# Inverse softmax sums by DMA, a transposed fold of the weights, and moved row sums in a fused attention and expert layer

## Chip, cores and metric

One core of a Trainium2 chip runs the whole layer in fp32. The metric is the device time of one execution in microseconds.

## What is computed

16 batches of 512 tokens and 128 features go through attention and a layer of experts; each adds a normalized result to its input:

```python
q = _lora_proj(x, Wq, qA, qB).reshape(b, s, NQ, HD).transpose(0, 2, 1, 3)
...
attn = jax.nn.softmax(jnp.einsum('bhqd,bhkd->bhqk', q, k) * ATTN_SCALE, axis=-1)
out = jnp.einsum('bhqk,bhkd->bhqd', attn, v)
...
probs = jax.nn.softmax(xf @ router_w + router_b, axis=-1)
tw, ti = jax.lax.top_k(probs, K)
tw = tw / jnp.sum(tw, axis=-1, keepdims=True)
...
h = jax.nn.silu(xf @ W1 + B1) @ W2 + B2
...
x = x + _layernorm(_L0_attn_ref(_layernorm(x, axis=-1), ...), axis=-1)
x = x + _layernorm(_L0_ffn_ref(_layernorm(x, axis=-1), ...), axis=-1)
```

There are 16 query heads and 4 key heads of 64, rotary positions on q and k, and rank-8 corrections (LoRA) to Wq, Wk, Wv and Wo. The expert layer has 64 experts of width 32, of which a token uses 8, and two shared ones of width 256.

## The kernel before

**Prologue** (0 to 87.4 us). TensorE turns the weights Wq, Wk, Wv by products with the identity, adding the rank products in PSUM (lines 1568 and 1569), ACT copies them out (847), VectorE splits them into a high part (rounded to fp32r) and a low part (1193, 1195): most products run as high x high, low x high and high x low. Wo is turned the same way (1578, 1579) between the first projections. Then batch 0 is projected: 12 jobs `proj` (1279 to 1281), rope's products on VectorE (915, 921; v copied at 919), rope's sums on GpSimd (594 to 602), and `turn` (1286) with its split by ACT (696, 701) and VectorE (`stack_lo`, 931 and 935) into `q_block` and `k_pair`.

**Attention** (87.4 to some 1852 us). 16 slots, one a batch b, of 16 periods r; t = 16b + r. Two periods serve one pair of heads: 8 pairs. In a period, TensorE makes the transposed scores of t (`scores_t`, 1325 to 1331, with the maxima subtracted by a product), a projection or turn for batch b+1, the plain scores of t+5 (`scores_ahead`, 1302), from which VectorE takes row maxima (945), and the product with v of t-1 (`attend`, 1343). ACT takes exp (709) and copies outputs and q and k. GpSimd adds the four 128x1024 blocks of a pair (612 and 616 in even and odd periods, 619 also in odd ones); from their total TensorE gets the row sums of the pair (`row_sums`, 1355) in every second period.

**The outputs of batch b-1** are finished inside slot b: at r=0 the last row sums, at r=1 the reciprocal (949) and its high and low parts (723, 954). From r=2 to 5 `spread_inverse` (1370) multiplies these with 0/1 columns, one pair ahead of the projection and one at the period's end, so that each pair's inverse lies over 128 partitions in PSUM; VectorE multiplies the output with it (`scale_out`, 961). From r=5 on ACT rounds a pair (`out_hi`, 730), GpSimd makes the low part (`out_low`, 626), and TensorE projects it with Wo from r=6, alone (1380 to 1382) or, where a projection of q, k, v falls in the same period, half by half beside it (`project_halves`, 1407 and 1408: "joint" periods r = 6, 8, 9, 10, 12, 13). The halves need the bank `ps_prep`, which is free when `stack_lo` has read the last turn. Then come norm and residual (974) and the store.

The order on each engine is that of its program text; semaphores join them. For a period of VectorE:

```python
if b > 0 and spread_at(r - 1, 4) is not None:
    scale_out(b - 1, spread_at(r - 1, 4))
kind, c, n = job_at(t - 1, 3)
if kind == "turn":
    stack_lo(c, n)
...
if t + AHEAD < ALL:
    maxima(2 * (t + AHEAD))
```

**Experts** (to 2434.3 us). 16 slots of 20 chunks. Each chunk: up and down products on TensorE, silu and a rounding on ACT, weighing on VectorE (1055) with routing weights that were written to DRAM and loaded back over all partitions (`wide_first`, `wide_rest`, line 524), low parts on GpSimd (634). Weighing runs 7 chunks ahead. The table `ROUTER_AT` puts the router's steps for the next batch at chunks relative to that batch's first.

Of the kernel before, what the change touches and what calls it, by code (L numbers as in the profile page):

```python
# [5 lines left out]
F32 = mybir.dt.float32  # L6
# [5 lines left out]
P = 128  # L12
# [32 lines left out]
def layer_program(nc, ctx, args, x1_dram, weight_dram, out):  # L45
    (x, Wq, Wk, Wv, Wo, qA, qB, kA, kB, vA, vB, oA, oB, router_w, router_b,
     w1, b1, w2, b2, sw1, sb1, sw2, sb2, cos_t, sin_t, ident_d, sel_d, sel_m_d, one_hot_d, low_rows_d) = args
# [15 lines left out]
    ROUND_LAG = 2  # L63
    GATED, SPLITS = 5, 8
# [44 lines left out]
    wo_hi = sb("wo_hi", [P, PAIRS, D], F32R)  # L109
    wo_lo = sb("wo_lo", [P, PAIRS, D], F32R)  # L110
    o_hi = sb("o_hi", [P, 2, S], F32R)
# [4 lines left out]
    sel = sb("sel", [P, PAIRS, 2, P], F32R)  # L116
    sel_max = sb("sel_max", [P, GP, P], F32R)
    one_hot = sb("one_hot", [P, PAIRS, 32])
    low_rows = sb("low_rows", [P, 1])
# [3 lines left out]
    inv_hi = sb("inv_hi", [P, S // 2], F32R)  # L123
    inv_split = sb("inv_split", [P, S // 2], F32R)
# [14 lines left out]
    def over(start, *tensors):  # L139
# [63 lines left out]
    w_raw, b_raw, wo_raw = over(  # L203
        at_probs,
        ("w_raw", [P, OCH, P], F32),
        ("b_raw", [P, OCH + 1, RANK], F32),
        ("wo_raw", [P, PAIRS * P], F32))
    w_fold, sel_raw, sel_max_raw = over(
        at_k0 + 16384,
        ("w_fold", [P, 3, 512], F32),  # L210
        ("sel_raw", [P, PAIRS, 2, P], F32),
# [5 lines left out]
    wo_fold = o_t[:, 0:2, :]  # L217
# [10 lines left out]
    ps_y = [ps_out, ps_post]  # L228

# [4 lines left out]
    w_loaded = sem("w_loaded")  # L234
    wo_loaded = sem("wo_loaded")
    set_pe = sem("set_pe")
# [25 lines left out]
    roped = sem("roped")  # L262
    rope_sum = sem("rope_sum")
# [3 lines left out]
    spread_done = sem("spread_done")  # L267
    y_turned = sem("y_turned")
    inv_done = sem("inv_done")
    inv_hi_done = sem("inv_hi_done")  # L270
    inv_lo_done = sem("inv_lo_done")
# [104 lines left out]
    INV_HI = 1  # L376
    SPREAD = 2
# [9 lines left out]
    def spread_at(r, side):  # L387

        pair = 2 * (r - SPREAD) + (side == 4)
        return pair if 0 <= pair < PAIRS else None  # L390

    def spread_bank(pair, alone):
        return half_bank[pair % 4] if alone else ps_post[:]


    def lora_of(o):
# [3 lines left out]
    ROUTER_AT = {"rstd": -15, "stats": -14, "norm0": -11, "norm1": -10, "norm2": -9, "norm3": -8, "turn": -6, "split": -5,  # L400
                 "logits": -3, "shift": -2, "exp": -1, "top": 1, "match": 2, "pick": 2, "weigh": 3,
                 "turn_weights": 5, "copy": 5}
# [4 lines left out]
    Y_COPIED, Y_TURN, Y_STATS, Y_NORM, Y_SUM = 0, 3, 5, 8, 13  # L407
# [4 lines left out]
    A_BIAS, A_BIAS_SPLIT, A_W1_SPLIT, A_W2_SPLIT = 1, 2, 3, 9  # L412
    A_STATS, A_NORM, A_TURN, A_LOGITS, A_SHIFT, A_PICK, A_TURN_W = 10, 11, 12, 12, 13, 14, 15
# [42 lines left out]
    def _(sp):  # L456
# [8 lines left out]
        sp.dma_start(sel_raw[:], sel_d).then_inc(const_loaded, 16)  # L465
        sp.dma_start(sel_max_raw[:], sel_m_d).then_inc(const_loaded, 16)
        sp.dma_start(one_hot[:], one_hot_d).then_inc(const_loaded, 16)
        sp.dma_start(low_rows[:], low_rows_d).then_inc(const_loaded, 16)
# [17 lines left out]
        def load_x_again(a):  # L486

            if a.has(1, 0):
                sp.wait_ge(x1_done, a.nth(1, 0))
            sp.dma_start(x_again[:], x_tiles[:, bass.ds(a.index() * TT, TT), :]).then_inc(x_again_loaded, 16)  # L490

# [33 lines left out]

        def store_first_rows():
            store_rows(Batch(0))
            sp.wait_ge(rows_stored, 16)
            for k in range(EC):
                if k == WIDE_EARLY:  # L530
                    sp.wait_ge(sums_done, ALL // 2)
                if k == 2 * WIDE_EARLY:
                    sp.wait_ge(o_low, NB * PAIRS)
                sp.dma_start(wide(k), wide_source(Batch(0), k)).then_inc(wide_loaded[k], 16)
# [6 lines left out]
        def slot(b, left=0, first=False):  # L541
            if left >= 2:
                load_x(b.plus(2))
            if not left:
                load_experts()
                load_first_x1()
            if not first:
                load_x_again(b.plus(-1))
                store_x1(b.plus(-1))
# [12 lines left out]
        for b in range(NB):  # L562
            slot(Batch(b), left=NB - 1 - b, first=b == 0)
        load_x_again(Batch(NB - 1))
# [1099 lines left out]
```

## Time and profile before

| | us |
|---|---|
| median of 3 runs | 2435.25 (2431.98 to 2436.52) |
| profiled execution | 2436.09 |
| its span | 2434.3 |
| TensorE busy | 2283.1 (94%) |
| GpSimd busy | 1836.5 (75%) |
| VectorE busy | 1639.1 (67%) |
| ACT busy | 1282.1 (53%) |

The span runs from the first to the last instruction of the core; the execution's time has a little around it. Busy shares are means over four stages that differ, so the rows below are taken by stage. An idle time in brackets stands before its instruction, with what ended it.

### The profile page before, as it was taken

The numbers are of one execution on the slowest core, as the hardware profiler recorded it, in microseconds if no ns is written. First come the engines' busy times: TensorE is split into PE (matmuls) and PEld (weight loads), VectorE is DVE, ScalarE is ACT, GpSimd is POOL, SyncE is SP. The second block draws the span as 40 slices with busy tenths as digits, with TensorE's granted clock in tenths as the row PEclk, the third lists the DMA queues.
The fourth block names the chain that finished last, engine by engine and source line by source line (L and its number), as shares of the span: only waits on it lengthen the run. The fifth ranks groups of instructions, "written<-read, shape, count | busy, mean of one in ns | idle before, by whom it ended". The sixth has DMA issues, their size and how long they took to land.

```text
span 2434.3 us, 36445 instructions
## 1 busy us (share of the span) xinstructions
PE 2283.1 (94%) x13430; PEld 1350.4 (55%) x13430; DVE 1639.1 (67%) x2770; ACT 1282.1 (53%) x1851; POOL 1836.5 (75%) x1350
## 2 busy tenths in 40 slices
PE   7799999999999999999999999999997799999998
PEld 5445555555555555555555555555544677777776
DVE  3657666676757575666657576666676588888885
ACT  1244444444444444444444444444444587888876
POOL 2477877777787878787777878787766588888888
PEclk7899999999999999999999999999999899999999
DMA  2000000000000000000000000000103366666673
GB/s 59 5 1 10 1 14 5 10 14 1 14 1 14 1 14 1 14 14 1 14 1 14 1 14 1 14 1 10 45 12 96 97 176 182 151 154 159 173 178 100
DMA packets 100493, 108.70 MB, mean 45 GB/s; under 512 B 8358, under 2 KB 62676, under 8 KB 100188
## 3 DMA queue, kind: packets, MB, share of 16 engines
q1 hardware_dynamic: 98524, 105.01, 16.7%
q8 instruction: 108, 1.77, 0.3%
q10 hardware_dynamic: 1792, 1.36, 0.2%
q14 instruction: 69, 0.57, 0.1%
HBM read 89.57 MB, written 16.78 MB: 44 GB/s over the span
## 4 chain that ended last, share of the span: by engine, by line
PE 72%; ACT 10%; DVE 8%; POOL 5%; issue 5%; DVEq 0%; DMA 0%; POOLq 0%; SPq 0%; ACTq 0%
PE ps_out L1343 19%; ACT probs L709 9%; PE ps_pair L1302 6%; PE ps_pair L1325 6%; PE ps_prep L1286 4%; PE ps_pair L1331 4%; PE ps_pair L1327 4%; PE ps_pair L1329 4%; POOL gated_lo L634 3%; PE ps_sum L1355 3%; PE ps_post L1408 2%; DVE x_norm L888 2%; PE ps_prep L1308 2%; PE ps_post L1370 1%; PE ps_prep L1279 1%
## 5 line engine op out<-in xcount | busy, mean ns | idle before, releaser
L945 DVE TENSOR_REDUCE neg_max<-ps_pair 128x2 f32<-128x1024 f32 x512 | 609.0, 1219 | 262.4 <-PE ps_pair L1302 262.4
L709 ACT ACTIVATE probs<-ps_pair 128x1024 f32<-128x1024 f32 x512 | 501.8, 1026 | 214.6 <-PE ps_pair L1331 212.7
L1343 PE MATMUL ps_out<-probs,v_sb 128*64 128x512 f32 x2048 | 498.1, 607 | 0.0
L634 POOL TENSOR_TENSOR gated_lo<-gated,gated_hi 128x512 fp32r<-128x512 f32 x320 | 420.6, 1344 | 91.6 <-ACT gated_hi L770 77.3
L616 POOL TENSOR_TENSOR probs_sum<-probs_sum,probs 128x1024 f32<-128x1024 f32 x128 | 304.2, 2377 | 193.7 <-ACT probs L709 193.7
L612 POOL TENSOR_TENSOR probs_sum<-probs 128x1024 f32<-128x1024 f32 x128 | 304.4, 2378 | 162.5 <-ACT probs L709 162.5
L619 POOL TENSOR_TENSOR probs_sum<-probs_sum,probs 128x1024 f32<-128x1024 f32 x128 | 303.3, 2370 | 18.9 <-POOL probs_sum L616 0.9
L1302 PE MATMUL ps_pair<-k_pair,q_block 64*128 64x512 f32 x1024 | 221.1, 466 | 38.5 <-ACT probs L709 30.2
L1343 PEld LDWEIGHTS ps_out<-probs,v_sb 128*64 128x64 f32 x2048 | 124.8, 136 | 221.8 <-issue 221.6
L719 ACT ACTIVATE o_t<-ps_out 128x512 f32<-128x512 f32 x128 | 76.4, 597 | 313.2 <-PE ps_out L1343 313.2
L1325 PE MATMUL ps_pair<-q_block,k_pair 64*128 64x512 f32 x1024 | 230.7, 447 | 8.3 <-DVE neg_max L945 8.3
L1331 PE MATMUL ps_pair<-max_rows,sel_max 64*128 64x512 f32 x1024 | 203.9, 394 | 0.0
L1327 PE MATMUL ps_pair<-q_block,k_pair 64*128 64x512 f32 x1024 | 203.4, 393 | 0.0
L1329 PE MATMUL ps_pair<-q_block,k_pair 64*128 64x512 f32 x1024 | 202.7, 392 | 0.0
L770 ACT ACTIVATE gated_hi<-gated 128x512 fp32r<-128x512 f32 x320 | 200.4, 627 | 0.1
L1302 PEld LDWEIGHTS ps_pair<-k_pair,q_block 64*128 64x128 f32 x1024 | 96.0, 185 | 159.0 <-ACT probs L709 70.7
L760 ACT ACTIVATE ps_pair<-ps_pair,bias_cols 128x512 f32<-128x512 f32 x208 | 137.4, 661 | 77.1 <-PE ps_pair L1456 76.1
L626 POOL TENSOR_TENSOR o_lo<-o_t,o_hi 128x512 fp32r<-128x512 f32 x128 | 165.3, 1292 | 8.3 <-ACT o_hi L730 8.1
L696 ACT ACTIVATE q_block<-ps_prep 128x512 fp32r<-128x512 f32 x120 | 71.8, 599 | 182.8 <-PE ps_prep L1286 182.8
L915 DVE TENSOR_TENSOR rope_c<-ps_prep,cos_sb 128x256 f32<-128x256 f32 (+1 forms) x180 | 107.7, 598 | 77.0 <-PE ps_prep L1281 65.3
L961 DVE TENSOR_TENSOR o_t<-o_t,ps_post 128x512 f32<-128x512 f32 x120 | 82.4, 686 | 108.5 <-PE ps_post L1370 108.5
L1055 DVE TENSOR_TENSOR gated<-ps_pair,wide_rest 128x512 f32<-128x512 f32 x144 | 96.5, 678 | 81.5 <-ACT ps_pair L760 81.5
(215 smaller groups left out, 4609.0 us busy)
## 6 DMA issues: line engine op xcount, KB each, us to landing
wide_rest<-routing_weights SPq DMA_DIRECT2D x192, 256.0 KB, 6.8
wide_first<-routing_weights SPq DMA_DIRECT2D x64, 256.0 KB, 3.9
routing_weights<-weight_rows SPq DMA_DIRECT2D x16, 512.0 KB, 4.2
x_in<-in_L_attn_x_dram SPq DMA_DIRECT2D x16, 256.0 KB, 3.3
x_again<-in_L_attn_x_dram SPq DMA_DIRECT2D x16, 256.0 KB, 3.5
x_after_attention<-y_t SPq DMA_DIRECT2D x16, 256.0 KB, 2.4
x_in<-x_after_attention SPq DMA_DIRECT2D x16, 256.0 KB, 9.1
xe_again<-x_after_attention SPq DMA_DIRECT2D x16, 256.0 KB, 9.3
```

Source lines behind the costliest of these rows:

```text
L612: nc.gpsimd.tensor_tensor(total, probs[:, at, :, :], probs[:, at + 1, :, :], ALU.add).then_inc(add_done, 1)
L616: nc.gpsimd.tensor_tensor(total, total, probs[:, at, :, :], ALU.add).then_inc(half_added, 1)
L619: nc.gpsimd.tensor_tensor(total, total, probs[:, at + 1, :, :], ALU.add).then_inc(add_done, 1)
L634: nc.gpsimd.tensor_tensor(gated_lo[:, g % SPLITS, :], gated[:, g % GATED, :], gated_hi[:, g % SPLITS, :].bitcast(F32), ALU.subtract).then_ ...
L709: nc.scalar.activation(probs[:, s % 4, :, :], ps_pair[s % 2][:], ACT.Exp).then_inc(exp_done, 1)
L945: nc.vector.reduce_max(neg_max[:, group % 2, qt, pair % GP:P:HD], ps_pair[i][:], AX_X, negate=True).then_inc(max_done, 1)
L1302: last = mm(ps_pair[i][:, j, :], q[rows, qt * P:(qt + 1) * P], k[rows, pair // GP, 0, :], start=True, stop=True)
L1325: mm(ps_pair[i][:, j, :], k[rows, 0, :], q_hi[rows, :], start=True, stop=False)
L1327: mm(ps_pair[i][:, j, :], k[rows, 0, :], q_lo[rows, :], start=False, stop=False)
L1329: mm(ps_pair[i][:, j, :], k[rows, 1, :], q_hi[rows, :], start=False, stop=False)
L1331: last = mm(ps_pair[i][:, j, :], sel_max[rows, pair % GP, :], max_rows[rows, t // 4 % 2, :], start=False, stop=True)
L1343: last = mm(ps_out[HD * j:HD * j + HD, :], v_sb[b % 2][:, kt, kv * HD:(kv + 1) * HD], probs[:, s % 4, j, :], start=(kt == 0), stop=(kt == ...
```

## The change

Inverse sums: SP stores them to DRAM and loads them back spread over 128 partitions, 256 KB a pair, into a ring of four buffers. Rounding, split, 0/1 columns and the `spread` products go. `scale_out` reads two SBUF tensors and stands behind both maxima, at r=4 to 11.

```diff
+        def store_inverse(a):
+
+            sp.wait_ge(inv_done, a + 1)
+            for k in range(4):
+                rows = inv_sum[32 * k:32 * k + PAIRS, :].unsqueeze(1).to_broadcast([PAIRS, COPIES, S // 2])
+                sp.dma_start(inverse_dram[a, :, k // 2, :, (k % 2) * (S // 2):(k % 2 + 1) * (S // 2)], rows).then_inc(inv_stored, 16)
+
+        def load_inverse(a, pair):
+            n = a * PAIRS + pair
+            if pair == 0:
+                sp.wait_ge(inv_stored, 4 * 16 * (a + 1))
+            if n >= INV_RING:
+                sp.wait_ge(scaled, n - INV_RING + 1)
+            source = inverse_dram[a, pair].rearrange("j c s -> (j c) s").unsqueeze(1).to_broadcast([2 * COPIES, HD // COPIES, S])
+            sp.dma_start(inv_wide[:, n % INV_RING, :], source).then_inc(inv_loaded[pair], 16)
...
             n = a * PAIRS + pair
-            dve.wait_ge(spread_done, n + 1)
+            dve.wait_ge(inv_loaded[pair], 16 * (a + 1))
             dve.wait_ge(o_copied, n + 1)
-            nc.vector.tensor_tensor(o_t[:, n % O_RING, :], o_t[:, n % O_RING, :], spread_bank(pair, alone), ALU.mult).then_inc(scaled, 1)
+            nc.vector.tensor_tensor(o_t[:, n % O_RING, :], o_t[:, n % O_RING, :], inv_wide[:, n % INV_RING, :], ALU.mult).then_inc(scaled, 1)
...
+                elif kind == "proj":
+                    copy_values(c, n)
                 if t + AHEAD < ALL:
                     maxima(2 * (t + AHEAD) + 1)
-                if b > 0 and r == INV_HI:
-                    inverse_lo(b - 1)
+                if b > 0 and SCALE <= r < SCALE + PAIRS:
+                    scale_out(b - 1, r - SCALE)
```

GpSimd's `out_low` goes between the two adds of odd periods:

```diff
                 nc.gpsimd.tensor_tensor(total, total, probs[:, at, :, :], ALU.add).then_inc(half_added, 1)
+                if between:
+                    out_low(*between)
                 pool.wait_ge(exp_done, 2 * t + 2)
                 pool.wait_ge(half_added, t // 2 + 1)
                 nc.gpsimd.tensor_tensor(total, total, probs[:, at + 1, :, :], ALU.add).then_inc(add_done, 1)
...
+                low = (b - 1, r - O_SPLIT) if b > 0 and O_SPLIT <= r < O_SPLIT + PAIRS else None
+                add_probs(t, between=low)
+                if low and t % 2 == 0:
+                    out_low(*low)
```

Row sums of a pair n: those of even n go to t = 2n+3, between the transposed scores and the projection or scores ahead; those of odd n stay at t = 2n+2, behind `attend`.

```diff
-                if b > 0 and spread_at(r, 1) is not None:
-                    spread_inverse(b - 1, spread_at(r, 1))
                 if b == NB - 1:
                     ahead(r, 1)
+                if t % 4 == 3:
+                    row_sums(t // 2 - 1)
                 if joint(b, r):
...
                 if t > 0:
                     attend(t - 1)
-                if t % 2 == 0 and t > 0:
+                if t % 4 == 0 and t > 0:
                     row_sums(t // 2 - 1)
                 prepare(t, 3)
```

The copy of v leaves `rope_products` and goes behind the first maximum; only its first one in a batch waits for `attend`:

```diff
-            if col == 2:
-                if c >= 2:
-                    dve.wait_ge(pv_done, (c - 1) * PERIODS)
-                nc.vector.tensor_copy(v_sb[c % 2][:, tt, :], bank[:, width:512])
             dst = rope_s[r][:, 0:512] if col < 2 else rope_c[r][:, width:512]
             nc.vector.tensor_tensor(dst.rearrange("p (h i) -> p h i", i=HALF), src, sn,
                                     ALU.mult).then_inc(roped, 1)
+
+        def copy_values(c, n):
+            tt, col = tile_and_columns(n)
+            if col == 2:
+                if c >= 2 and n == 0:
+                    dve.wait_ge(pv_done, (c - 1) * PERIODS)
+                bank = prep_bank(c, ("proj", n))
+                nc.vector.tensor_copy(v_sb[c % 2][:, tt, :], bank[:, NKV * HD:512]).then_inc(values_copied, 1)
```

The fold turns each w as it is and adds rank products of 512 columns from a second bank on VectorE; k and v come first, the splits of q stand among the first rope products, and Wo is prepared in slot 0 (rank products at r=1, 2; turns at r=3, 4):

```diff
+        for n in FOLD_ORDER:
+            if n == 2:
+                pe.wait_ge(w_loaded, 2 * 16)
+            else:
+                pe.wait_ge(wq_loaded, 16)
+            for i in range(4):
+                last = turn(turned_bank[n][:, i * P:(i + 1) * P], w_raw[:, 4 * n + i, :], ident[:])
+            last.then_inc(set_pe, 1)
...
+        for n in FOLD_ORDER:
+            if n == 2:
+                mm(ps_sum[:, 0:256], lora_a[:, 1, :], o_flat[:, 8 * P:10 * P], start=True, stop=True)
+                last = mm(ps_sum[:, 256:512], lora_a[:, 2, :], o_flat[:, 10 * P:12 * P], start=True, stop=True)
+            else:
+                last = mm(rank_bank[n], lora_a[:, 0, :], o_flat[:, 4 * n * P:(4 * n + 4) * P], start=True, stop=True)
+            last.then_inc(set_pe, 1)
...
+        fold(2)
+        split_w(2)
+        fold(0)
+        fold(1)
...
         for n in range(PROJ + 2):
             if n < PROJ:
                 rope_products(0, n)
+                copy_values(0, n)
+            if n < 2:
+                split_w(n)
+            if n == 2:
+                norm_x(Batch(1))
             if n >= 2:
...
+        def prepare_wo(r):
+            if WO_RANK <= r < WO_RANK + 2:
+                half = r - WO_RANK
+                if half:
+                    pe.wait_ge(wo_dve, half)
+                mm(ps_post[:], lora_b[:, OCH, :], oa_raw[:, half * 512:half * 512 + 512], start=True, stop=True).then_inc(wo_pe, 1)
+            if WO_TURN <= r < WO_TURN + 2:
+                half = r - WO_TURN
+                pe.wait_ge(wo_dve, half + 2)
+                for o in range(4):
+                    last = turn(ps_post[:, o * P:(o + 1) * P], wo_sum[:, half, o * P:(o + 1) * P], ident[:])
+                last.then_inc(wo_pe, 1)
```

Router and the stretch behind the last slot: the steps `turn` and `turn_weights`/`copy` move from -6 and 5 to -5 and 7, the turn of the result from 3 to 4; in the last slot the router's steps for the first expert batch move by about one period forward. Behind it four chunks of `up` go ahead of the projections of batch 15, as do their activation and weighing:

```diff
-        inverse_lo(NB - 1)
+        for c in range(EARLY):
+            weigh_hidden(Batch(0), c)
         for pair in range(PAIRS):
-            scale_out(NB - 1, pair, alone=True)
+            scale_out(NB - 1, pair)
         y_stats(NB - 1)
-        for k in range(LEAD):
-            weigh_hidden(Batch(0), k)
-            if k == 0:
-                y_shift_of(NB - 1)
-            if k == 3:
-                residual(NB - 1)
+        weigh_hidden(Batch(0), EARLY)
+        y_shift_of(NB - 1)
+        for c in range(EARLY + 1, LEAD):
+            weigh_hidden(Batch(0), c)
+        residual(NB - 1)
```

Three places in the order of the instructions. VectorE, slot 1, from the scale or turn that opens r=6 to the first row of r=7 (`o_t<-o_t` is the scale, `neg_max` a maximum, `q_block` and `k_pair` the `stack_lo`); before:

```order
L961 TENSOR_TENSOR o_t<-o_t,ps_post 128x512
L935 TENSOR_TENSOR k_pair<-ps_prep,k_pair 128x4x128
L945 TENSOR_REDUCE neg_max<-ps_pair 128x2
L915 TENSOR_TENSOR rope_c<-ps_prep,cos_sb 128x512
L921 TENSOR_TENSOR rope_s<-ps_prep,sin_sb 128x512
L945 TENSOR_REDUCE neg_max<-ps_pair 128x2
L931 TENSOR_TENSOR q_block<-ps_prep,q_block 128x4x128
```

and now:

```order
L971 TENSOR_TENSOR k_pair<-ps_prep,k_pair 128x4x128
L981 TENSOR_REDUCE neg_max<-ps_pair 128x2
L947 TENSOR_TENSOR rope_c<-ps_prep,cos_sb 128x512
L949 TENSOR_TENSOR rope_s<-ps_prep,sin_sb 128x512
L981 TENSOR_REDUCE neg_max<-ps_pair 128x2
L993 TENSOR_TENSOR o_t<-o_t,inv_wide 128x512
L967 TENSOR_TENSOR q_block<-ps_prep,q_block 128x4x128
```

The scale has gone from the head of the period to its end, behind the second maximum, and the next period's `stack_lo` now follows it directly.

GpSimd, slot 1, an odd period (`probs_sum<-probs_sum,probs` twice) and the even one behind it; before:

```order
L616 TENSOR_TENSOR probs_sum<-probs_sum,probs 128x1024
L619 TENSOR_TENSOR probs_sum<-probs_sum,probs 128x1024
L626 TENSOR_TENSOR o_lo<-o_t,o_hi 128x512
L612 TENSOR_TENSOR probs_sum<-probs 128x1024
L626 TENSOR_TENSOR o_lo<-o_t,o_hi 128x512
L594 TENSOR_TENSOR rope_c<-rope_c,rope_s 128x8x32
L595 TENSOR_TENSOR rope_c<-rope_c,rope_s 128x8x32
```

and now:

```order
L659 TENSOR_TENSOR probs_sum<-probs_sum,probs 128x1024
L644 TENSOR_TENSOR o_lo<-o_t,o_hi 128x512
L664 TENSOR_TENSOR probs_sum<-probs_sum,probs 128x1024
L655 TENSOR_TENSOR probs_sum<-probs 128x1024
L644 TENSOR_TENSOR o_lo<-o_t,o_hi 128x512
L629 TENSOR_TENSOR rope_c<-rope_c,rope_s 128x8x32
L630 TENSOR_TENSOR rope_c<-rope_c,rope_s 128x8x32
```

In the odd period `o_lo` has moved ahead of the second add; in the even one nothing has moved.

TensorE, slot 1, r=3 from the second block of transposed scores to the turn; before:

```order
L1325 MATMUL ps_pair<-q_block,k_pair 128x512 x2
L1327 MATMUL ps_pair<-q_block,k_pair 128x512 x2
L1329 MATMUL ps_pair<-q_block,k_pair 128x512 x2
L1331 MATMUL ps_pair<-max_rows,sel_max 128x512 x2
L1370 MATMUL ps_post<-inv_split,sel 128x256 x2
L1302 MATMUL ps_pair<-k_pair,q_block 128x512 x4
L1308 MATMUL ps_prep<-ident,neg_max 128x128 x4
L1343 MATMUL ps_out<-probs,v_sb 64x512 x4
L1286 MATMUL ps_prep<-ident,rope_s 128x128 x4
```

and now:

```order
L1398 MATMUL ps_pair<-q_block,k_pair 128x512 x2
L1400 MATMUL ps_pair<-q_block,k_pair 128x512 x2
L1402 MATMUL ps_pair<-q_block,k_pair 128x512 x2
L1404 MATMUL ps_pair<-max_rows,sel_max 128x512 x2
L1428 MATMUL ps_sum<-probs_sum,one_hot 32x256 x4
L1375 MATMUL ps_pair<-k_pair,q_block 128x512 x4
L1381 MATMUL ps_prep<-ident,neg_max 128x128 x4
L1416 MATMUL ps_out<-probs,v_sb 64x512 x4
L1359 MATMUL ps_prep<-ident,rope_s 128x128 x4
```

The spread (L1370) is gone, and the four products of a row sum stand in its place, ahead of the scores ahead.

## Rows read from the trace of the kernel before

**Rows 1.** Windows, prologue and slot 8: us, busy us (count) by engine, PEclk.
```profile
0.00:87.40 87.40, 59.40 (x209) 38.79 (x209) 46.09 (x86) 14.19 (x25) 19.63 (x34) 0.71 0.16 44
...
858.80:969.70 110.90, 108.16 (x700) 57.63 (x698) 72.66 (x105) 52.75 (x72) 86.16 (x61) 1.00 0.03 8
```

**Rows 2.** TensorE's waits: us in total, times, longest us.
```profile
PE ps_prep L1441 <- DVE weight_split L1031: 29.1, 15, 7.0
```

**Rows 3.** PE and DVE timelines, prologue: start, us, engine, line, operation [idle <-releaser].
```profile
14.67 0.49 PE L1568 MATMUL ps_pair<-ident,w_raw 128*128 128x128 f32 x2 [1.79 <-ACT o_t L838]
...
33.01 0.80 PE L1279 MATMUL ps_pair<-wqkv_hi,xt_hi 128*128 128x512 f32 x1 [1.93 <-DVE wqkv_lo L1195]
...
47.03 0.42 DVE L915 TENSOR_TENSOR rope_c<-ps_pair,cos_sb 128x256 f32<-128x256 f32 x1 [9.97 <-PE ps_pair L1281]
...
71.78 0.68 DVE L1203 CAST wo_hi<-o_t 128x1024 fp32r<-128x1024 f32 x1
```

**Rows 4.** Timeline of PE, slot 8, ends of r=1 and r=2.
```profile
871.51 0.66 PE L1286 MATMUL ps_prep<-ident,rope_s 128*128 128x128 f32 x4
...
872.10 0.50 PE L1325 MATMUL ps_pair<-q_block,k_pair 64*128 64x512 f32 x2
...
877.82 0.64 PE L1355 MATMUL ps_sum<-probs_sum,one_hot 128*32 128x256 f32 x8
...
878.39 0.66 PE L1286 MATMUL ps_prep<-ident,rope_s 128*128 128x128 f32 x4
...
879.21 0.50 PE L1325 MATMUL ps_pair<-q_block,k_pair 64*128 64x512 f32 x2
```

**Rows 5.** Timelines of PE and DVE, slot 8, waits at r=0, 1, 3.
```profile
864.62 0.66 PE L1286 MATMUL ps_prep<-ident,rope_c 128*128 128x128 f32 x4 [0.29 <-DVE rope_c L921]
...
865.75 0.50 PE L1325 MATMUL ps_pair<-q_block,k_pair 64*128 64x512 f32 x2 [0.48 <-DVE neg_max L945]
...
882.54 0.49 PE L1302 MATMUL ps_pair<-k_pair,q_block 64*128 64x512 f32 x2 [0.34 <-ACT probs L709]
...
863.81 0.42 DVE L919 COPY v_sb<-ps_prep 128x256 f32<-128x256 f32 x1 [2.17 <-PE ps_out L1343]
```

**Rows 6.** Timelines of POOL and DVE, last slot, two subtractions.
```profile
1799.22 1.48 POOL L626 TENSOR_TENSOR o_lo<-o_t,o_hi 128x512 fp32r<-128x512 f32 x1
...
1790.67 0.69 DVE L1093 TENSOR_TENSOR w_lo<-w_sb,w_hi 128x512 fp32r<-128x512 f32 x1
...
1799.59 1.65 DVE L1093 TENSOR_TENSOR w_lo<-w_sb,w_hi 128x512 fp32r<-128x512 f32 x1
```

**Rows 7.** Timelines of POOL, DVE and PE, slot 8, r=9 to 10.
```profile
925.29 2.36 POOL L619 TENSOR_TENSOR probs_sum<-probs_sum,probs 128x1024 f32<-128x1024 f32 x1
...
927.99 0.69 DVE L931 TENSOR_TENSOR q_block<-ps_prep,q_block 128x512 fp32r<-128x512 f32 x1 [0.66 <-ACT q_block L696]
...
929.21 0.39 PE L1407 MATMUL ps_prep<-wqkv_hi,xt_hi 64*128 64x512 f32 x1
```

**Rows 8.** The page's DMA issues: count, KB each, median us to landing.
```profile
wide_first<-routing_weights SPq DMA_DIRECT2D x64, 256.0 KB, 3.9
...
routing_weights<-weight_rows SPq DMA_DIRECT2D x16, 512.0 KB, 4.2
...
x_after_attention<-y_t SPq DMA_DIRECT2D x16, 256.0 KB, 2.4
...
x_in<-x_after_attention SPq DMA_DIRECT2D x16, 256.0 KB, 9.1
```

**Rows 9.** Timeline of DVE, one steady expert slot.
```profile
2044.81 0.67 DVE L1043 COPY weight_rows<-ps_prep 64x512 f32<-64x512 f32 x1
...
2057.16 0.68 DVE L1055 TENSOR_TENSOR gated<-ps_pair,wide_first 128x512 f32<-128x512 f32 x1
...
2060.07 0.69 DVE L1055 TENSOR_TENSOR gated<-ps_pair,wide_first 128x512 f32<-128x512 f32 x1 [0.52 <-ACT ps_pair L760]
...
2078.44 0.67 DVE L1043 COPY weight_rows<-ps_prep 64x512 f32<-64x512 f32 x1
```

## Prediction of the change's time

> **What bounds the kernel now.** I read the busy times by stage first. In one attention slot TensorE is busy 108.16 of 110.90 us while VectorE has 72.66 and GpSimd 86.16 [rows 1]: there a matmul that goes away counts nearly in full, a microsecond on another engine counts only where TensorE waits for it. The prologue is another case (59.40 of 87.40) [rows 1]. The list of TensorE's waits then tells that, in the expert slots, the split of the routing weights is waited for 15 times, 29.1 us in all and 7.0 in the longest [rows 2]. So four stages are costed apart, all against the profiled execution (2436.09 us, span 2434.3), which is 0.84 above the median of the three runs, 2435.25. A difference of about 0.2% (5 us) is what a measurement of this kernel can tell from none.
>
> **Prologue.** The fold of q, k and v starts on TensorE at 14.67, the first projection at 33.01, and VectorE idles 9.97 us before 47.03 while TensorE prepares Wo [rows 3]. The change turns each w once in place of two small products per 128 columns, takes k and v first so that the q columns come later, and moves Wo into slot 0. 24 fp32 pairs from 14.67 to 31 become 12 transposes that need no rank weights, and three 512-column rank products. I put the first projection at 20: 14.67, some 1.5 for the k/v rank products, then ACT's copy, three VectorE folds and a split, about 4. That is -13. The idle 9.97 goes; split and fold of wo, 1.9 on VectorE at 71.78 [rows 3], goes too. Against this the two q splits (2.3) and the norm of x for batch 1 (1.3) now stand inside VectorE's chain of rope products, which bounds the rest of the prologue. -13 - 10 - 1.9 + 3.6 = -21.3; I take **-21**. Ends: -24 (the 3.6 hidden), -12 (the first projection comes only at 29). Slot 0 pays for Wo: eight transposes (four cost 0.59 [rows 4]) and two rank products of 512 columns, some 3.1, less two row sums: **+2**.
>
> **Slots 1 to 14, what goes.** Turns followed directly by the next scores take 0.59 (871.51 to 872.10); with one spread between, 0.82 (878.39 to 879.21) [rows 4]. So a spread costs 0.23 and eight cost 1.84. A row sum takes 0.57 (877.82 to 878.39) [rows 4]. Of four that move one period later, those at r=2 and r=14 land at r=3 and r=15, where no projection stands between transposed scores and the scores ahead and TensorE waits 0.34 for exp to free the bank [rows 5]: I take two as saved, 1.14 (the other two move from one full period to another). At r=0 the copy of v waits 2.17 for attend and holds rope's second product, so TensorE waits 0.29 for the turn and 0.48 for the maxima behind it [rows 5]; the copy now stands behind the first maximum: 0.77. In all 3.75.
>
> **Slots 1 to 14, what comes.** The scale by the inverse, 0.69 alone, no longer reads PSUM but two SBUF tensors. The trace has that shape on VectorE: the split of w (128x512, two SBUF inputs) takes 0.69 at 1790.67 beside an idle GpSimd, and 1.65 at 1799.59, where GpSimd subtracts from 1799.22 for 1.48, and it ends 0.54 after that ends [rows 6]. So such an instruction stands still until GpSimd is done. The Trainium skill, page "SBUF — State Buffer", sections "SBUF: two separate sides" and "Who interferes with whom", has this as a rule against the change: a VectorE instruction with two SBUF inputs and a GpSimd instruction that reads SBUF share a pair of ports under "an exclusive lock, not a bandwidth split", and whichever starts first keeps it for its whole duration. The trace agrees (0.69 against 1.65); without the rule the scale would cost 0.69 beside other work, and the sum would be 41 lower.
> Now the place. At r=9 (920.42 to 927.25) the second add of GpSimd starts at 925.29 for 2.36; VectorE's second maximum has ended 0.66 before 927.99, at 927.33; there the second half of the turn's copy (L931) runs, to 928.68, and TensorE begins the next halves in that bank at 929.21 [rows 7]. In the change o_lo (1.30) goes between the two adds, so the second one runs 926.5 to 928.8. The scale, asked for at 927.3, waits and ends at 929.5; L931 queued behind it ends at 930.2. TensorE, for which the bank was free 0.5 early before, waits 1.0. Four periods of a slot follow such an odd period (r=6, 8, 10, 12): four times 1.0. Some 0.27 of each is taken from the wait for exp that follows [rows 5], so 2.9 a slot. Ends: nothing (the POOL add is over before the scale comes), or all eight scales so delayed, 8 x 1.0.
> Net 3.75 - 2.9 = 0.85 a slot, 14 slots: **-12** (ends -52 and +60). SP's eight loads of 256 KB a slot land in 3.9 by the nearest row [rows 8], two to three periods ahead of their use at r=4 to 11; the ring frees a buffer a period. ACT loses a 0.42 rounding, VectorE a 0.48 split; neither waits for anything. Behind the loads on SP stand the load of x again and the store of y, due at the slot's end; nothing on TensorE asks for them sooner.
>
> **Slot 15 and behind it.** In slot 15 the same gain stands against scales that share VectorE with the splits of expert weights: **0** (-5 to +5). Behind it, the inverse goes out (2.4) and comes back (3.9) [rows 8], 6.3 for the split and spread of about 2; but four chunks of up move ahead of the projections into that wait. GpSimd, whose o_lo and gated_lo then follow each other, bounds what follows. **+3.5** (-3 to +10).
>
> **Experts, 14 steady slots of 33.63 us** (2044.81 to 2078.44 [rows 9]). Turning the weights two chunks later gives the routing chain 3.4 us, 1.68 a chunk. TensorE's wait, (29.1 - 7.0)/14 = 1.6 a slot [rows 2], need not come back as time: between x_norm and the router's logits VectorE goes from one weighing to the next, idle only 0.52, before 2060.07 [rows 9], so most of the wait moves to x_norm. I take that 0.5: **-7**. Ends: 0, and 1.6 x 14 = -22.
>
> Sum: -21 + 2 - 12 + 0 + 3.5 - 7 = -34.5; 2436.1 - 34.5 = 2401.6, on the median's footing **2401**.
>
> **Rivals.** *B, the scale finds GpSimd free:* the add is over by the time the maxima are, TensorE sees no wait. For it: before, the add ends 927.65, only 0.3 after the maximum [rows 7]. Against: o_lo between the adds pushes it 1.3 on. 2.9 x 14 = 41 less: 2360.
> *C, the routing wait goes wholly:* TensorE bounds the experts. For it: 29.1 us of waits have this one releaser [rows 2]. Against: VectorE's 0.52 of idle [rows 9]. -22 in place of -7: 2386.
> *E, the moved row sums are not absorbed:* they then only moved, and the change does not save them. 0.57 x 2 x 14 = 16 more: 2417. Against: the 0.34 of wait in the place they go to [rows 5].
> *D, slower:* the weight rows are copied at 2044.81 and the next batch's first weighing is at 2057.16, 12.35 later [rows 9]; two chunks off leaves 9.0. Copy 0.67, store 4.2 and load 3.9 need 8.8 [rows 8]. It decides from a landing over 4.1. At 7, on the way to the 9.1 of x in the same stretch [rows 8], the first weighing is 2.9 late in every slot and with it gating and TensorE: +41, and the -7 is gone: 2449.
>
> **How the numbers follow.** Forecast 0.50 (own range 2383 to 2419, from the ends of prologue, tail and half of the slots' term), B 0.20, C 0.10, E 0.10, D 0.10. The range 2352 to 2431 leaves out D and the lower part of B with C added. Slower by over 0.2% is D and a little of the end +60 of the slots: 0.12. Within 0.2%, 2430 to 2440: the end of E with the tail's +10: 0.05. Faster: 0.83.
>
> **What would show it.** Right: the first transposed scores at 66 to 67; the scales of odd r at 1.5 to 2.2 us on VectorE, those with GpSimd idle at 0.69; TensorE waiting about 1 us for q_block or k_pair before the halves at r=6, 8, 10 and 12; slots of 110 us; no row sum's wait at r=3. In the experts the wait for the weight split gone, slots near 33.1. Wrong: scales all at 0.7 with slots near 107 (B); slots over 111 (eight scales late); a new wait for the wide load ahead of the first weighing and slots over 35 (D); a prologue that ends after 75.

## The result and the profile after

| | before | changed |
|---|---|---|
| median | 2434.54 us (4 runs, 2431.98 to 2436.52) | 2378.74 us (4 runs, 2378.17 to 2380.55) |
| ratio | | 0.9773 (0.9756 to 0.979) |
| span of the profiled execution | 2434.3 | 2378.8 |

The time fell by 55.8 us; the forecast was 34 and its range, 2352 to 2431, holds the result. The narrower range that the prediction gave to its own mechanism, 2383 to 2419, does not. Where the 55.5 us of the two spans lie is read from the first instruction of each stage on TensorE. In the timeline of the kernel before, slots 1 and 15 begin at the first two lines, and at the third, in the third chunk of the first expert batch, the x of the second expert batch is turned; slot 0 began at 87.42:

```profile
193.02 0.50 PE L1325 MATMUL ps_pair<-q_block,k_pair 64*128 64x512 f32 x2
...
1744.50 0.50 PE L1325 MATMUL ps_pair<-q_block,k_pair 64*128 64x512 f32 x2
...
1891.17 1.11 PE L1428 MATMUL ps_prep<-ident,x_norm 128*128 128x128 f32 x4 [7.70 <-DVE x_norm L888]
```

The same places in the changed kernel, ahead of them the start of slot 0:

```profile
64.56 0.79 PE L1398 MATMUL ps_pair<-q_block,k_pair 64*128 64x512 f32 x2
...
171.49 0.50 PE L1398 MATMUL ps_pair<-q_block,k_pair 64*128 64x512 f32 x2
...
1685.54 0.51 PE L1398 MATMUL ps_pair<-q_block,k_pair 64*128 64x512 f32 x2
...
1844.36 1.11 PE L1503 MATMUL ps_prep<-ident,x_norm 128*128 128x128 f32 x4 [6.12 <-DVE x_norm L920]
```

| stage | before | changed | difference | forecast |
|---|---|---|---|---|
| prologue | 87.42 | 64.56 | -22.9 | -21 |
| slot 0 | 105.60 | 106.93 | +1.3 | +2 |
| slots 1 to 14 | 1551.48 | 1514.05 | -37.4 | -12 |
| slot 15, to the end of the last reciprocal | 109.93 | 113.25 | +3.3 | 0 |
| from there to the turn of x | 36.74 | 45.57 | +8.8 | +3.5 |
| experts, to the end | 543.13 | 534.44 | -8.7 | -7 |

The rows of the last reciprocal stand further below. The window view of the changed kernel, prologue and slot 8, answers to [rows 1]. The columns are the length, the busy time (and count) of TensorE, its weight loads, VectorE, ACT and GpSimd, the granted clock, and the busy share and GB/s of the DMA engines:

```profile
0.00:64.60 64.60, 39.31 (x151) 24.57 (x151) 46.25 (x90) 13.07 (x23) 20.03 (x34) 0.79 0.16 44
...
930.00:1038.20 108.20, 105.08 (x684) 55.61 (x682) 77.33 (x105) 51.95 (x71) 88.94 (x61) 1.00 0.11 30
```

In the prologue VectorE is now busy for 46.25 of 64.60 us. In slot 8 TensorE has lost 3.08 us of work and the slot 2.7; the idle time is larger by 0.4. The list of TensorE's waits (us in total, times, longest), which answers to [rows 2]; the first line is of the kernel before, the others of the changed one:

```profile
PE ps_prep L1428 <- DVE x_norm L888: 19.0, 15, 7.7
...
PE ps_prep L1503 <- DVE x_norm L920: 24.8, 15, 6.1
...
PE ps_pair L1375 <- ACT probs L747: 19.5, 82, 0.4
...
PE ps_prep L1469 <- DVE k_pair L971: 17.8, 14, 1.3
...
PE ps_prep L1510 <- DVE xe_lo L1037: 10.7, 14, 0.9
...
PE ps_prep L1516 <- DVE weight_split L1076: 8.5, 2, 7.0
...
PE ps_prep L1469 <- DVE q_block L967: 8.2, 14, 0.6
```

The wait for the split of the weights has gone from 29.1 to 8.5, of which 7.0 stands once at the start. In its place the wait for `xe_lo` has grown from 0.4 to 10.7 and that for `x_norm` from 19.0 to 24.8. New are the waits for `k_pair` and `q_block`, 26 us over 14 slots, 1.86 a slot. Where they are shows in the timelines of GpSimd, VectorE and TensorE, slot 8, r=5 to 6 (966.80), r=7 to 8 (981.91) and r=10:

```profile
965.35 1.28 POOL L644 TENSOR_TENSOR o_lo<-o_t,o_hi 128x512 fp32r<-128x512 f32 x1
...
966.58 2.41 POOL L664 TENSOR_TENSOR probs_sum<-probs_sum,probs 128x1024 f32<-128x1024 f32 x1
...
964.92 2.35 DVE L981 TENSOR_REDUCE neg_max<-ps_pair 128x2 f32<-128x1024 f32 x2
...
967.18 2.35 DVE L993 TENSOR_TENSOR o_t<-o_t,inv_wide 128x512 f32<-128x512 f32 x1
...
969.46 0.68 DVE L971 TENSOR_TENSOR k_pair<-ps_prep,k_pair 128x512 fp32r<-128x512 f32 x1
...
970.19 0.49 PE L1469 MATMUL ps_prep<-wqkv_hi,xt_hi 64*128 64x512 f32 x1 [1.27 <-DVE k_pair L971]
...
980.75 1.27 POOL L644 TENSOR_TENSOR o_lo<-o_t,o_hi 128x512 fp32r<-128x512 f32 x1 [1.33 <-ACT o_hi L764]
...
981.98 2.85 POOL L664 TENSOR_TENSOR probs_sum<-probs_sum,probs 128x1024 f32<-128x1024 f32 x1
...
981.01 1.55 DVE L993 TENSOR_TENSOR o_t<-o_t,inv_wide 128x512 f32<-128x512 f32 x1
...
998.20 0.49 PE L1469 MATMUL ps_prep<-wqkv_hi,xt_hi 64*128 64x512 f32 x1 [0.59 <-DVE q_block L967]
```

At r=5 o_lo stands between the adds, the second add runs 966.58 to 968.99, and the scale, begun at 967.18, takes 2.35 in place of 0.69 and ends 0.54 after the add: the same 0.54 as in [rows 6]. The `stack_lo` behind it ends at 970.14, and TensorE has waited 1.27. At r=10 it is 0.59. But at r=7 (and r=11) o_lo waits for ACT until 980.75, the scale stands beside o_lo (1.55 long, again ending 0.54 after its end) and comes before the second add, and now the add stands still: 2.85 in place of 2.38. No product waits there. In these rows whichever of the two comes first holds the other.

By period, as medians over slots 2 to 13 of the distance between the first transposed scores (us):

| r | 0 | 1 | 2 | 3 | 4 | 5 | 6 | 7 | 8 | 9 | 10 | 11 | 14 |
|---|---|---|---|---|---|---|---|---|---|---|---|---|---|
| before | 7.60 | 6.34 | 7.11 | 7.04 | 6.72 | 6.55 | 7.40 | 6.71 | 6.80 | 6.83 | 7.40 | 6.80 | 7.14 |
| changed | 6.73 | 6.12 | 6.11 | 6.80 | 6.19 | 6.12 | 7.91 | 7.21 | 6.79 | 6.81 | 7.20 | 7.21 | 6.55 |

### The profile page after: what moved, and what is told of

It is laid out like the page before. It is cut to its first block, busy times and chain, and to the rows that moved or that the text cites. A ratio compares the mean times of both kernels' runs of the same rounds, so it can differ in the third digit from the quotient of the medians.

```text
span 2378.8 us, 36045 instructions
## 1 busy us (share of the span) xinstructions
PE 2220.9 (93%) x13126; PEld 1308.2 (55%) x13126; DVE 1712.2 (72%) x2762; ACT 1269.3 (53%) x1835; POOL 1878.8 (79%) x1350
## 3 DMA queue, kind: packets, MB, share of 16 engines
q8 instruction: 105, 1.72, 0.3%
HBM read 122.07 MB, written 20.97 MB: 60 GB/s over the span
## 4 chain that ended last, share of the span: by engine, by line
PE 61%; DVE 15%; ACT 8%; issue 7%; POOL 7%; DMA 1%; DVEq 0%; SPq 0%; POOLq 0%; ACTq 0%
PE ps_out L1416 17%; ACT probs L747 8%; PE ps_pair L1375 6%; POOL gated_lo L671 5%; PE ps_pair L1398 5%; PE ps_prep L1359 4%; PE ps_pair L1404 3%; PE ps_pair L1400 3%; PE ps_pair L1402 3%; DVE neg_max L981 3%; DVE o_t L993 3%; PE ps_sum L1428 2%; PE ps_post L1470 2%; PE ps_prep L1352 2%; PE ps_prep L1469 2%
## 5 line engine op out<-in xcount | busy, mean ns | idle before, releaser
L659 POOL TENSOR_TENSOR probs_sum<-probs_sum,probs 128x1024 f32<-128x1024 f32 x128 | 304.6, 2380 | 146.0 <-ACT probs L747 146.0
L664 POOL TENSOR_TENSOR probs_sum<-probs_sum,probs 128x1024 f32<-128x1024 f32 x128 | 319.2, 2494 | 9.8
L1375 PE MATMUL ps_pair<-k_pair,q_block 64*128 64x512 f32 x1024 | 214.9, 463 | 26.7 <-ACT probs L747 19.5
L993 DVE TENSOR_TENSOR o_t<-o_t,inv_wide 128x512 f32<-128x512 f32 x128 | 168.3, 1316 | 6.8 <-DMA inv_wide<-inverse_sums 6.8
```

The costliest lines, as they stand in the source:

```text
L659: nc.gpsimd.tensor_tensor(total, total, probs[:, at, :, :], ALU.add).then_inc(half_added, 1)
L664: nc.gpsimd.tensor_tensor(total, total, probs[:, at + 1, :, :], ALU.add).then_inc(add_done, 1)
L1375: last = mm(ps_pair[i][:, j, :], q[rows, qt * P:(qt + 1) * P], k[rows, pair // GP, 0, :], start=True, stop=True)
```

## Experiments

All are the changed kernel with one edit; "slots" are the mean of slots 1 to 14 (108.15 us in the changed kernel), and "the turn of x" is that of the table above. The kernel before, run beside them, took 2435.4 to 2435.6 (medians). The changed kernel was not run again beside them, and in the profiled executions the prologue, which these edits leave nearly alone, ended between 62.84 and 65.41; so a difference of 2 or 3 us of the whole time tells little, and the lengths of the stages tell more.

**o_lo behind both adds again.**

```diff
-                add_probs(t, between=low)
-                if low and t % 2 == 0:
+                add_probs(t)
+                if low:
                     out_low(*low)
```

> The changed kernel (2378.7 us) with one part undone: o_lo of GpSimd stands behind both adds in odd periods again. In the changed kernel TensorE waits 1.27 us at r=6 and 0.59 at r=10 of each slot for the stack_lo that is queued behind a scale; GpSimd's second add of the period before ends 8.3 us after that period's start. Theory (the scale stands still beside the add): without o_lo the add ends 1.3 earlier, the wait at r=6 falls to 0.2 to 0.4 and that at r=10 to 0, slots of 108.16 us fall to 106.6 to 106.9, in all 18 to 22 us less, near 2358. Rival 1 (the waits belong to the scale's later place alone): waits and time as they are, 2379. Rival 2 (GpSimd goes on from add to o_lo without letting the scale in): waits grow by up to 1.3 each, 2379 to 2410.

Measured 2366.01 us (2363.85 to 2366.74), 12.7 less; slots 107.40. GpSimd, VectorE and TensorE, r=5 to 6 of slot 8:

```profile
958.43 2.38 POOL L664 TENSOR_TENSOR probs_sum<-probs_sum,probs 128x1024 f32<-128x1024 f32 x1
...
960.77 1.73 POOL L644 TENSOR_TENSOR o_lo<-o_t,o_hi 128x512 fp32r<-128x512 f32 x1
...
960.07 1.29 DVE L993 TENSOR_TENSOR o_t<-o_t,inv_wide 128x512 f32<-128x512 f32 x1
...
961.28 0.68 DVE L971 TENSOR_TENSOR k_pair<-ps_prep,k_pair 128x512 fp32r<-128x512 f32 x1
...
962.65 0.46 PE L1469 MATMUL ps_prep<-wqkv_hi,xt_hi 64*128 64x512 f32 x1 [0.85 <-POOL o_lo L644]
```

The add ends 7.25 after its period's start in place of 8.31, and the scale, which still ends 0.55 after it, is 1.29 long in place of 2.35: its length follows the add's end. The wait at r=10 has gone (7.20 to 6.82). At r=6 it has changed its releaser: TensorE now waits 0.85 for o_lo, which stands behind the add and takes 1.73 in place of 1.28 because the scale came first. So the stalling is shown and rivals 1 and 2 fall; the expected 18 to 22 was too large, since o_lo was itself due at r=6.

**The scale behind the next stack_lo.**

```diff
                 if kind == "x" and t > 0:
                     x_lo(c)
+                if b > 0 and SCALE < r <= SCALE + PAIRS:
+                    scale_out(b - 1, r - SCALE - 1)
...
-                if b > 0 and SCALE <= r < SCALE + PAIRS:
-                    scale_out(b - 1, r - SCALE)
```

> The changed kernel with the scale moved behind the stack_lo that opens the next period (r=5 to 12). Theory (stack_lo is late only because it is queued behind a scale that stands still beside GpSimd's add): the scale at r=6 is as long as before (2 us and more), but TensorE's waits of 1.27 at r=6 and 0.59 at r=10 go; slots fall by 1.8 to 106.4, 26 us in all, near 2353. Rival (the bank is late for another reason, such as the ACT half of the turn, or the scale now holds up the maxima): waits stay or move to the maxima, 2370 to 2385.

Measured 2358.52 us (2357.64 to 2359.47), 20.2 less where 26 had been expected; slots 106.71. VectorE and TensorE, r=6 of slot 8:

```profile
957.72 0.69 DVE L971 TENSOR_TENSOR k_pair<-ps_prep,k_pair 128x512 fp32r<-128x512 f32 x1 [0.27 <-ACT k_pair L739]
...
958.33 1.40 DVE L993 TENSOR_TENSOR o_t<-o_t,inv_wide 128x512 f32<-128x512 f32 x1
...
960.22 0.50 PE L1375 MATMUL ps_pair<-k_pair,q_block 64*128 64x512 f32 x2 [0.20 <-ACT probs L747]
```

`stack_lo` is done 1.43 after the period's start, the scale still stands beside the add (1.40, less than the 2 expected since it begins later), and no wait for the bank is left; r=6 takes 6.84, r=10 6.82. The waits thus cost 1.44 a slot, not the 1.86 of their sum, since some 0.2 of wait for exp returns at each place (0.20 in the last row). This is the main term of the forecast measured by itself.

**Inverse spread by TensorE.** The edit puts back `inverse_hi`, `inverse_lo`, `spread_inverse`, the scale's operand in PSUM and its old places, and behind the last slot the old order, without the early `up`; the rest is as changed. One of its lines:

```diff
-            nc.vector.tensor_tensor(o_t[:, n % O_RING, :], o_t[:, n % O_RING, :], inv_wide[:, n % INV_RING, :], ALU.mult).then_inc(scaled, 1)
+            nc.vector.tensor_tensor(o_t[:, n % O_RING, :], o_t[:, n % O_RING, :], spread_bank(pair, alone), ALU.mult).then_inc(scaled, 1)
```

> The changed kernel with the inverse spread by TensorE as in the kernel before: rounding, split, 0/1 columns, spreads at r=2 to 5, the scale from PSUM at its old places, the stretch behind the last slot in its old order; fold, row sums, copy of v, o_lo and router as changed. Theory (the DMA only exchanges eight spreads of 0.23 us for 1.86 us of waits in each slot, and costs some 9 us behind the last slot): slots 108.0 to 108.4, the stretch behind the last slot 8 to 10 shorter, near 2370. Rival (the DMA is what made the slots shorter): slots near 110, 2395 or more.

Measured 2376.08 us (2374.24 to 2379.7): 2.7 less than the changed kernel, and the ranges of the two overlap; the profiled spans differ by 5.5. Slots 108.43 against 108.15; slot 15 to the turn of x 149.1 against 158.8. The VectorE groups by line (busy, mean ns of one | idle before), first of the changed kernel, then of this one:

```profile
L993 DVE TENSOR_TENSOR o_t<-o_t,inv_wide 128x512 f32<-128x512 f32 x128 | 168.3, 1316 | 6.8 <-DMA inv_wide<-inverse_sums 6.8
```

```profile
L989 DVE TENSOR_TENSOR o_t<-o_t,ps_post 128x512 f32<-128x512 f32 x120 | 82.4, 686 | 91.5 <-PE ps_post L1446 91.5
```

The two-SBUF scale takes 1316 ns in the mean, the one with an operand in PSUM 686. The join by DMA, the largest part of the change, is worth 0.28 a slot as it stands, and with the order behind the last slot it costs 9.7 from slot 15 on. Most of the gain of the slots, 2.39 of 2.67, comes from the rest.

**Row sums all behind attend again.**

```diff
-                if t % 4 == 3:
-                    row_sums(t // 2 - 1)
...
-                if t % 4 == 0 and t > 0:
+                if t % 2 == 0 and t > 0:
                     row_sums(t // 2 - 1)
```

> The changed kernel (2378.7 us, slots of 108.15) with all row sums behind attend at even t again. Theory (the sums at r=3 and r=15 lie in TensorE's wait for exp): r=2 and r=14 grow by 0.57 each, r=3 shrinks by 0.2 to 0.3 and r=15 by nothing, r=6 and r=10 grow by 0.57 and r=7 and r=11 shrink by 0.4 to 0.5; 1.0 to 1.2 a slot, 15 to 18 us, near 2395. Rival E of the prediction (the sums only moved): slots as they are, 2379.

Measured 2400.68 us (2399.54 to 2400.96), 22 more where 15 to 18 had been expected; slots 109.54, which is 19.5 of it. r=2, 6, 10 and 14 grow by 0.57 each, r=7 and 11 shrink by 0.51 and 0.41, r=3 and 15 stay to 0.01. TensorE's wait for exp is

```profile
PE ps_pair L1375 <- ACT probs L747: 38.1, 131, 0.4
```

against 19.5 in the changed kernel: a moved sum at r=3 and r=15 adds nothing to its period, it lies in that wait. Rival E falls.

**v copied between rope's products again.**

```diff
+            if col == 2:
+                if c >= 2:
+                    dve.wait_ge(pv_done, (c - 1) * PERIODS)
+                nc.vector.tensor_copy(v_sb[c % 2][:, tt, :], bank[:, width:512]).then_inc(values_copied, 1)
...
-                elif kind == "proj":
-                    copy_values(c, n)
```

> The changed kernel with the copy of v back between rope's two products, waiting for attend as before. Theory (that copy held up the turn and the maxima): r=0 grows by 0.8 to 0.9, r=1 by 0.2, other periods stay; 14 to 16 us in all, near 2394. Rival (r=0 grew shorter because the rounding of the inverse and its neighbours are gone): slots as they are, 2379.

Measured 2398.16 us (2395.59 to 2402.03), 19.4 more in the median and 15.0 in the profiled spans; slots 109.28, r=0 7.59 and r=1 6.34, the others as they were. VectorE and TensorE, r=0 and the start of r=1 in slot 8:

```profile
942.21 0.42 DVE L951 COPY v_sb<-ps_prep 128x256 f32<-128x256 f32 x1 [2.18 <-PE ps_out L1417]
...
943.02 0.66 PE L1360 MATMUL ps_prep<-ident,rope_c 128*128 128x128 f32 x4 [0.29 <-DVE rope_c L953]
...
944.15 0.50 PE L1399 MATMUL ps_pair<-q_block,k_pair 64*128 64x512 f32 x2 [0.47 <-DVE neg_max L985]
```

The copy waits 2.18 for attend, and the turn (0.29) and the next scores (0.47) wait behind it, as in [rows 5].

**Router back to its old chunks.**

```diff
-"turn": -5, "split": -5
+"turn": -6, "split": -5
...
-                 "turn_weights": 7, "copy": 7}
+                 "turn_weights": 5, "copy": 5}
...
-    Y_COPIED, Y_TURN, Y_STATS, Y_NORM, Y_SUM = 0, 4, 5, 8, 13
+    Y_COPIED, Y_TURN, Y_STATS, Y_NORM, Y_SUM = 0, 3, 5, 8, 13
```

> The changed kernel with the router's turn, turn of weights and copy back at -6, 5 and 5 and the turn of the result back at 3. Theory (TensorE's wait for the split of the routing weights, 1.6 a slot, comes back, but most of it is only exchanged for the wait for x_norm and xe_lo): expert slots of 33.20 grow to 33.6, 6 to 10 us in all, near 2387. Rival C (the wait was worth its full 1.6 a slot): near 2400. Rival (expert slots shortened for another reason): 2379.

Measured 2387.45 us (2385.68 to 2387.97), 8.7 more; expert slots 33.69 against 33.20. Its waits:

```profile
PE ps_prep L1516 <- DVE weight_split L1076: 30.7, 16, 7.0
...
PE ps_prep L1503 <- DVE x_norm L920: 18.2, 15, 6.1
...
PE ps_prep L1510 <- DVE xe_lo L1037: 1.9, 2, 1.4
```

22.2 us of wait for the split of the weights come back, 15.4 of the other two go, and the time moves by 8.7. Most of the wait was exchanged, as the forecast had it; rival C falls.

**Expert parts ahead of the outputs' parts behind the last slot.** ACT's `gate_hi` and GpSimd's `gate_lo` of chunks 0 to 3 go before the loop over pairs (GpSimd's edit; ACT's is like it):

```diff
+        for c in range(EARLY):
+            gate_lo(Batch(0), c)
         for pair in range(PAIRS):
             out_low(NB - 1, pair)
...
-        for c in range(LEAD):
+        for c in range(EARLY, LEAD):
             gate_lo(Batch(0), c)
```

> The changed kernel; behind the last slot, the high and low parts of the first four expert chunks (ACT and GpSimd) are made ahead of the output's parts instead of behind them, in the 13 us in which GpSimd idles for the inverse. Theory (GpSimd's eight gated_lo in a row, 1831.4 to 1841.3, hold back the first down product, 3.1 us, and the rstd and x_norm behind them, 6.1 us): four of them less there are 5 us earlier x_norm, near 2374. Rival (the outputs' o_lo come later by as much, or the wait for the split of the weights takes it up): within 1 of 2379.

Measured 2376.39 us (2375.34 to 2377.32), 2.35 less, half of what was expected and too little to be told from none; the stretch from slot 15 to the turn of x, 155.8 for 158.8, is 3.0 shorter. GpSimd and TensorE:

```profile
1803.54 5.38 POOL L671 TENSOR_TENSOR gated_lo<-gated,gated_hi 128x512 fp32r<-128x512 f32 x4 [8.61 <-ACT gated_hi L810]
...
1810.74 0.77 PE L1443 MATMUL ps_post<-o_hi,wo_hi 128*128 128x512 f32 x1 [8.62 <-POOL o_lo L644]
...
1840.14 1.12 PE L1507 MATMUL ps_prep<-ident,x_norm 128*128 128x128 f32 x4 [8.95 <-DVE x_norm L924]
```

The four parts lie in the idle time and the wait of the first down product is gone. But GpSimd is at them until 1808.92, so that its first o_lo and the first projection come 1.2 later (13.29 after the reciprocal's end in place of 12.07), as the rival had it; TensorE then waits 8.95 for x_norm in place of 6.12, and the next batch's turn follows after 32.8 in place of 31.5.

**Both costs taken away.** The scale behind `stack_lo`, and the inverse of batch 15 alone spread by TensorE in the old order, with the 0/1 columns loaded late into the ring of the inverses:

```diff
+                sp.wait_ge(scaled, (NB - 1) * PAIRS)
+                sp.dma_start(sel_raw[:], sel_d).then_inc(sel_loaded, 16)
...
-        for pair in range(PAIRS):
-            project(a, pair)
+        for pair in range(PAIRS + 3):
+            if pair >= 3:
+                project(a, pair - 3)
+            if pair < PAIRS:
+                spread_inverse(a, pair)
```

> A version meant to beat both: the changed kernel with the scale behind the next stack_lo (2358.5 us alone) and, behind the last slot only, the inverse of batch 15 spread by TensorE in the old order, with the 0/1 columns loaded late into the ring of the inverses. Theory (the two costs are apart): slots 106.7, the stretch from the last slot's start to the second expert turn of x 9 us shorter than 158, in all 2348 to 2351. Rival (the late load and the rounding of 1 MB of columns delay the last slot, or the wide loads come late): 2355 or more.

Measured 2353.02 us (2351.59 to 2355.29), ratio 0.9664 (0.9649 to 0.9678) to the kernel before: the fastest here, 25.7 below the changed kernel. Slots 106.83, slot 15 to the turn of x 149.9 in place of 158.0 with the scale moved alone. VectorE's reciprocal and TensorE's first projection behind the last slot:

```profile
1778.69 1.76 DVE L1003 RECIPROCAL inv_sum<-ps_sum 128x256 f32<-128x256 f32 x1 [1.85 <-PE ps_sum L1459]
...
1785.15 0.77 PE L1481 MATMUL ps_post<-o_hi,wo_hi 128*128 128x512 f32 x1 [2.03 <-POOL o_lo L656]
```

4.70 from the reciprocal's end to the first projection, where the changed kernel takes 12.07 (below). It is 2 us above the expectation; 0.12 a slot, 1.7 in all, are longer than with the scale moved alone, and why stays open. Slot 15 is as long as in the changed kernel (112.85 to the reciprocal's end), so what was won back lies behind it.

## Why the prediction held, and where it was off

The forecast by stages is 21 us short of the fall: the slots fell by 25.4 more than their term, and slot 15 and what follows it rose by 8.7 more than theirs. The two errors are of opposite sign: without the second the forecast would have been some 30 off, so that it came as near as 21 is luck in part.

**The prologue** (-22.9 for -21) went as worked out. The first projection comes at 18.24 for 20:

```profile
18.24 0.77 PE L1352 MATMUL ps_pair<-wqkv_hi,xt_hi 128*128 128x512 f32 x1 [1.25 <-DVE wqkv_lo L1254]
```

VectorE's chain behind it has no gap like the 9.97; the longest is 1.63. No run took a part of the prologue back, so this division of its gain is read from rows and not shown by an experiment. Slot 0 (+1.3 for +2) and the experts (-8.7 for -7; a steady slot 33.20 for 33.63) are right in size, and the reason of the second is shown by the run with the router put back.

**Slots 1 to 14** were right in mechanism and wrong in size: -2.67 a slot for -0.85. What goes was put at 3.75. With the waits taken away by the scale's move the slot is 106.71 for 110.82, so 4.11 go; of these the row sums are 1.39 and the copy of v 1.13 by the runs that undo them, and the spreads 1.72 (the run that has them, 108.43, against the one with the scale moved, 106.71; 1.84 was forecast). The copy of v is worth more than the 0.77 counted, because r=1 gains 0.2 as well. What comes was put at 2.9, "four times 1.0". That is the step that failed: the periods r=6 and r=10 have the wait (1.27 and 0.59), r=8 and r=12 none. I had let o_lo go between the adds at its earliest; at r=7 and r=11 it waits for ACT's rounding, so the scale waits only for o_lo, gets ahead of the second add, and the add waits instead. The true price is 1.44 a slot: the 1.86 of the two waits less 0.21 at each, which the wait for exp behind them gives back (0.27 was forecast).

**Slot 15** to the end of the last reciprocal, +3.3 for 0: with o_lo behind both adds it is 110.80 in place of 113.25, so 2.4 of the 3.3 hang on o_lo's place; the rest stays open.

**Behind the last slot** +8.8 for +3.5, and that step failed too. The kernel before, VectorE and TensorE:

```profile
1852.67 1.76 DVE L949 RECIPROCAL inv_sum<-ps_sum 128x256 f32<-128x256 f32 x1 [0.59 <-PE ps_sum L1355]
...
1858.83 0.77 PE L1380 MATMUL ps_post<-o_hi,wo_hi 128*128 128x512 f32 x1 [2.05 <-POOL o_lo L626]
```

and the changed kernel, VectorE, SyncE's DMA issues, TensorE and GpSimd:

```profile
1797.03 1.76 DVE L987 RECIPROCAL inv_sum<-ps_sum 128x256 f32<-128x256 f32 x1 [0.99 <-PE ps_sum L1428]
...
1798.82 2.70 SPq L496 DMA_DIRECT2D inverse_sums<-inv_sum  x4
1804.61 2.45 SPq L505 DMA_DIRECT2D inv_wide<-inverse_sums  x4
...
1810.86 0.76 PE L1439 MATMUL ps_post<-o_hi,wo_hi 128*128 128x512 f32 x1 [7.41 <-POOL o_lo L644]
...
1831.39 9.92 POOL L671 TENSOR_TENSOR gated_lo<-gated,gated_hi 128x512 fp32r<-128x512 f32 x8
...
1832.71 0.50 PE L1547 MATMUL ps_out<-gated_lo,w_hi 128*128 128x512 f32 x1 [3.12 <-POOL gated_lo L671]
```

From the reciprocal's end to the first projection 4.40 became 12.07, 7.7 more, where the forecast had the store and load less the split and spread, 6.3 - 2 = 4.3. The term that was too small is the store: I had taken 2.4, the landing of one store of 256 KB, but here four stores are issued one after the other over 2.70, and the first load is issued 5.8 after the reciprocal's end. The first scale begins 3.2 later, at 1807.84. The early `up` products, which I had counted against this, fill 4.4 of the 12.07. GpSimd's eight `gated_lo` in a row, 9.92, hold the first down product 3.12, but from the last projection to the turn of x it is 18.8 in place of 19.9, so nothing is lost there. And the eight projections take longer, 14.7 in place of 12.5 with spreads among them, as the window view of the changed kernel shows for them (PEclk is the third number from the end):

```profile
1810.90:1825.50 14.60, 12.85 (x24) 6.94 (x25) 4.82 (x6) 3.79 (x6) 9.55 (x7) 0.50 0.47 124
```

and of the kernel before, in two parts:

```profile
1855.00:1864.00 9.00, 6.32 (x21) 4.84 (x21) 3.80 (x7) 3.17 (x6) 4.82 (x4) 0.62 0.74 209
...
1864.00:1871.00 7.00, 4.83 (x18) 3.15 (x19) 1.92 (x3) 2.20 (x4) 5.38 (x5) 1.00 0.60 154
```

After its wait of 7.41 TensorE has a granted clock of 0.50, the lower of its two levels (1.2 GHz), for all eight projections, 14.6 us; before, after waits of 2.85 and 2.05, it was back at 1.00 (2.4 GHz) for the later ones. The forecast had no term for that. It is not the same each time: with row sums, router or copy of v put back, which leave this stretch as it is, the projections took 12.9, 13.1 and 13.8. The run with spreads put back takes 37.1 from the reciprocal's end to the turn of x, 8.5 less than the changed kernel.

**Rivals.** B (no wait) is not what happened; two of the four places have no wait, but because the scale came before the add, not because the add was over. C and E fell by their runs. D (late routing rows): the wide loads landed in 3.9 at the median as before, and no wait for them is in TensorE's list; VectorE waited for them once, 4.4 at 2338.97, in one of the last expert slots, where D would have it in each.

## What to carry to other kernels

Replacing TensorE's broadcast by a DMA moves an operand from PSUM to SBUF, and here that made the VectorE instruction wait for a neighbour on GpSimd (1316 ns in the mean for 686); what mattered then was which instruction was queued behind it, and putting the urgent one first was worth 20 us. A row sum put where TensorE waits for another engine cost nothing here, the same sum beside a full stretch its whole 0.57. The round trip through DRAM kept no scale waiting within the loop and was paid in full behind its last turn (VectorE waited 6.8 for it in all, all of it there), so the last turn may keep the old way.

## What the runs showed of the hardware beyond expectation

The blocking works both ways: an add of 2.38 took 2.85 behind a scale (0.47 more), an o_lo of 1.28 took 1.73. The engine that came first was not disturbed in these rows (an add of 2.41, an o_lo of 1.27). With the whole join by DMA in place the bytes read rose from 89.57 to 122.07 MB, and the loads of the weights in the expert stage landed as before (wide_first 3.9).
